# Layer-0 weights by output block, first tiles by input block, low-rank products at the change of layer

### Which function is being tuned?

```python
def reference(x, cond_8, ...):
    # layer 0: weights summed over 8 matrices with the row's 8 values, masked
    w_bot = einsum('bg,got->bot', cond_8, weight * mask)
    x = x + einsum('bnt,bot->bno', x, w_bot) + bias
    # layer 1: one expert (argmax), 512 hidden channels
    hidden = silu(x @ W_up[e] + b_up[e]) * (x @ W_gate[e] + b_gate[e])
    x = x + hidden @ W_down[e] + b_down[e]
    # layer 2: top 2 of 8 experts by softmax, and a shared one, 1024 hidden channels each
    mlp = lambda g, u, d: (gelu(x @ g) * (x @ u)) @ d
    x = x + w_1 * mlp(expert_1) + w_2 * mlp(expert_2) + mlp(shared)
    # layer 3: base weights plus a low-rank product (8 x rank 16) weighed by the row's values
    x = x + x @ W_base + b_base + 2 * lora(x, As, Bs, cond_8)
    return x
```

### What does the change do?

Layer 0's weights are laid out in HBM by output block, and come as two times four pieces of 256 KB (one block, two slices) with each block's half of the mask behind it. The transfers of the condition columns, the identity and row 0's x are started by ACT instead of SP. `sum_row0(m)` sums one output block at a time, 16 matmuls of 256 columns in all, into two banks; masking and splitting follow block by block. The routing is cut in two: the first expert of all rows before the first tile, the second behind tile 0.

Tiles 0 and 1 are multiplied over input block 0 first, both of them, then over block 1 (`up_block`); tile 4 likewise over block 0 first. On DVE the add and split of each block stand between the splits of the first two tiles' weights. All four low-rank products move to the change of layer: rows 0 and 1 ahead of `down(3)`, rows 2 and 3 behind it, into other banks. Row 1's layer 0 moves behind `down` of tile 13, and its sums, the softmax and base steps to later tiles. The last `down` of block 0 and of the whole kernel signals each output block for itself (`half_done`), and `add_block` waits for each.

```diff
-            return [acc_ps[:, 1, :], act_ps[:, 1, :], lin_ps[:, 1, :], act_ps[:, 1, :]][b]
+            return [aux_ps[:, 0, :], aux_ps[:, 1, :], act_ps[:, 1, :], lin_ps[:, 1, :]][b]
...
-            sp.dma_start(cols[:, :], cols_d).then_inc(cols_in, 16)
-            sp.dma_start(ident[:, :], ident_d).then_inc(ident_in, 16)
-            for g in range(E):
-                sp.dma_start(w0[:, g, :], w0_d[:, g, :]).then_inc(w0_in[g], 16)
-                if g == 1:
-                    sp.dma_start(x_row(x_flat, 0), x_d[0]).then_inc(x_in[0], 16)
-                if g == 5:
-                    sp.dma_start(mask[:, :], mask_d).then_inc(mask_in, 16)
...
+            for m in range(CB):
+                for q in range(PAIRS):
+                    sp.dma_start(w0[:, m, 2 * q:2 * q + 2, :], w0_d[:, m, 2 * q:2 * q + 2, :]).then_inc(w0_in[m][q], 16)
+                sp.dma_start(w0_half(mask[:, :], m), w0_half(mask_d, m)).then_inc(mask_in[m], 16)
             sp.wait_ge(expert_ready, 1)
...
+            def up_block(n, c, xh, xl):
+
+                hi, lo = w_hi[:, n % SPLIT, :], w_lo[:, n % SPLIT, :]
+                if c == 0:
+                    pe.wait_ge(w_hi_ready, n + 1)
+                    pe.wait_ge(w_lo_ready, n + 1)
+                    if n >= 2:
+                        pe.wait_ge(act_ready, n - 1)
+                product(act_ps[:, n % 2, :], hi, lo, [c * P], xh[c:c + 1], xl[c:c + 1], c == 0, c == CB - 1,
+                        act_done if c == CB - 1 else None)
+                if c == 0 and n >= 2:
+                    pe.wait_ge(hid_ready, n - 1)
+                product(lin_ps[:, n % 2, :], hi, lo, [D + c * P], xh[c:c + 1], xl[c:c + 1], c == 0, c == CB - 1,
+                        lin_done if c == CB - 1 else None)
...
-                if n == 1:
-                    pe.wait_ge(w3_lora_ready, 2)
+                if n == TILES1 + 1:
+                    pe.wait_ge(w3_lora_ready, 3)
...
-                            i == 0, i == SIZE[k] - 1, down_done if m == CB - 1 else None)
+                            i == 0, i == SIZE[k] - 1,
+                            down_done if m == CB - 1 else half_done if split_end else None)
...
-            def sum_row0():
+            def sum_row0(m):
                 for g in range(E):
-                    pe.wait_ge(w0_in[g], 16)
-                    pe.wait_ge(diag_ready, g + 1)
-                    mm = pe.matmul(acc_ps[:, 0, :], diag[:, g, :], w0[:, g, :], start=g == 0, stop=g == E - 1)
+                    if g % 2 == 0:
+                        pe.wait_ge(w0_in[m][g // 2], 16)
+                    if m == 0:
+                        pe.wait_ge(diag_ready, g + 1)
+                    mm = pe.matmul(acc_ps[:, m, 0:D], diag[:, g, :], w0[:, m, g, :], start=g == 0, stop=g == E - 1)
...
-            sum_row0()
+            sum_row0(0)
+            sum_row0(1)
             layer0(0, 0)
             layer0(0, 1)
-            for b in range(B - 1):
-                lora(b)
-
-            for n, k, i, layer, b, u in TILES:
+            for c in range(CB):
+                x_block(1, 0)(c)
+                for n in range(2):
+                    up_block(n, c, *x_parts(0))
+            down(0)
+
+            for n, k, i, layer, b, u in TILES[2:]:
                 if n == TILES1:
 
 
+                    lora(0)
+                    lora(1)
+                    down(n - 1)
+                    lora(2)
+                    lora(3)
+                    for c in range(CB):
+                        x_block(layer, b)(c)
+                        up_block(n, c, *x_parts(b))
+                else:
+                    up(n, *x_parts(b), x_block(layer, b) if i == 0 else None)
+                    down(n - 1)
+                if (layer, b, u, i) == (2, 0, 1, 2):
                     layer0(1, 0)
-                    down(n - 1)
                     layer0(1, 1)
-                    lora(B - 1)
...
+            act_e.dma_start(cols[:, :], cols_d).then_inc(cols_in, 16)
+            act_e.dma_start(ident[:, :], ident_d).then_inc(ident_in, 16)
+            act_e.dma_start(x_row(x_flat, 0), x_d[0]).then_inc(x_in[0], 16)
             act_e.wait_ge(zeros_ready, 1)
+            act_e.activation(primed[:, len(BLOCKS):], zeros[:, 0:1], ACT.Exp).then_inc(primed_ready, 1)
...
                 if n == TILES1 - 1:
+                    prime(1)
+                    copy_lora(0)
+                    copy_lora(1)
                     split_x(2, 0, 0)
                     split_x(2, 0, 1)
+                    copy_lora(2)
+                    copy_lora(3)
...
                 for c in range(CB):
+                    dve.wait_ge(*((half_done, 2) if c == 0 else (down_done, NT)))
...
             diagonals()
+            routing_first()
+            split_x0(0, 0)
+            mask_row0(0)
+            split_x0(0, 1)
+            split_w0(0, 0)
```

More of the change, by code:

```diff
@@ L406, in split_x0 @@
                     act_e.wait_ge(l0_done, (b - 1) * CB)
-                act_e.activation(x_row(x0_hi, b % 2), x_row(x_flat, b), ACT.Copy).then_inc(x_hi_ready[0], CB)
+                for c in range(CB):
+                    act_e.activation(x_part(x0_hi, b % 2, c), x_part(x_flat, b, c), ACT.Copy).then_inc(x_hi_ready[0], 1)
             def split_x(layer, b, c):
@@ L465, in _ @@
                     split_x(3, BLOCKS[k - 1][1], 0)
[L466 removed]
+                if k == 2 and i == 4:
                     split_x(1, 1, 0)
@@ L529, in routing @@
                 pick(1, r_cond2[:, :, :])
-                for q in range(2):
-                    routed(dve.tensor_scalar(expert_f[:, :, q], r_pick[:, q, :], -1.0, float(E), ALU.mult, ALU.add))
-                dve.tensor_copy(expert[:, :], expert_f[:, :, :].rearrange("p b u -> p (b u)")).then_inc(expert_ready, 1)
+                chosen(1)
             def routing_softmax():
@@ L589, in split_x, with mask_row0 @@
[L589 to L593 removed]
+            def mask_row0(m):
+                dve.wait_ge(mask_in[m], 16)
+                dve.wait_ge(w0_row0_done, m + 1)
+                dve.tensor_tensor(w0_half(w0_masked[:, :], m), acc_ps[:, m, 0:D], w0_half(mask[:, :], m),
+                                  ALU.mult).then_inc(w0_masked_ready, 1)
@@ new lines, in between @@
+                if k == 2:
+                    if i == 1:
+                        both(split_x0, 1)
+                    if i == 3:
+                        both(add_l0, 1)
+                    if i == 5:
+                        both(split_x, 1, 1)
+                    if i in (2, 4, 6, 7):
+                        sum_w0(2, (2, 4, 6, 7).index(i))
+                if k == 3 and i >= 1:
+                    sum_w0(2, 3 + i)
+                if k == 4 and i == 2:
+                    sum_w0(2, 7)
@@ L748, in _ @@
             add_block(len(BLOCKS) - 1)
-            split_x(3, B - 1)
+            for c in range(CB):
+                split_x(3, B - 1, c)
             add_l3((B - 2) * CB + 1, len(L3_PIECES))
```

284 lines of the change are left out of this document (147 added, 137 removed).

### What did one profiled run look like?

One profiled execution on the slowest core, in us unless ns is written; L12 is line 12 of the kernel. 1 busy time (PEld: TensorE's weight loads), 2 busy tenths in 40 slices (PEclk: granted clock), 3 DMA queues, 4 the chain that ended last, 5 costly groups with the idle time before them and its releaser, 6 DMA issues.

```text
span 507.8 us, 6580 instructions
## 1 busy us (share of the span) xinstructions
PE 497.8 (98%) x2159; PEld 404.9 (80%) x2159; DVE 343.7 (68%) x606; ACT 259.1 (51%) x402; POOL 0.2 (0%) x4
## 2 busy tenths in 40 slices
PE   8897999999999999999999999999999999999996
PEld 3675888888888888888888888888888888888885
DVE  6695687776766678676677756575675666655645
ACT  3654555455654454456665535355654555444541
POOL 0000000000000000000000000000000000000000
PEclk9998999999999999999999999999999999999999
DMA  8942133333232242233233333222333233231002
GB/s 269 398 138 59 68 93 98 101 105 102 94 94 94 94 124 83 84 95 95 91 115 103 95 104 97 90 94 93 95 93 100 88 122 96 93 94 32 1 0 83
DMA packets 20625, 51.65 MB, mean 102 GB/s; under 512 B 2928, under 2 KB 3568, under 8 KB 20592
## 3 DMA queue, kind: packets, MB, share of 16 engines
q1 hardware_dynamic: 20592, 51.24, 31.4%
HBM read 49.13 MB, written 2.10 MB: 101 GB/s over the span
## 4 chain that ended last, share of the span: by engine, by line
PE 94%; DVE 2%; DMA 1%; ACT 1%; issue 1%; SPq 0%; DVEq 0%
PE act_ps L259 10%; PE act_ps L261 10%; PE act_ps L260 10%; PE lin_ps L259 10%; PE lin_ps L260 10%; PE lin_ps L261 10%; PE acc_ps L259 10%; PE acc_ps L260 10%; PE acc_ps L261 10%; PE aux_ps L259 1%; PE aux_ps L260 1%; PE aux_ps L261 1%; PE acc_ps L307 1%; DMA w<-w_in 1%; DVE hid L610 1%
## 5 line engine op out<-in xcount | busy, mean ns | idle before, releaser
L608 DVE TENSOR_TENSOR hid<-lin_ps,act 128x512 f32<-128x512 f32 x96 | 66.4, 691 | 109.1 <-PE lin_ps L261 108.9
L599 DVE TENSOR_TENSOR w_lo<-raw,w_hi 128x384 fp32r<-128x384 f32 (+1 forms) x222 | 122.7, 553 | 1.4 <-ACT w_hi L381 1.4
L387 ACT ACTIVATE act<-act_ps 128x512 f32<-128x512 f32 x96 | 57.4, 598 | 124.6 <-PE act_ps L261 124.6
L393 ACT ACTIVATE hid_hi<-hid 128x512 fp32r<-128x512 f32 x112 | 70.8, 632 | 86.8 <-DVE hid L608 73.1
L381 ACT ACTIVATE w_hi<-raw 128x768 fp32r<-128x768 f32 x112 | 93.9, 838 | 0.0
L616 DVE TENSOR_TENSOR hid_lo<-hid,hid_hi 128x512 fp32r<-128x512 f32 x112 | 77.4, 691 | 23.8 <-ACT hid_hi L393 23.8
L259 PE MATMUL act_ps<-x_hi,w_hi 128*128 128x512 f32 x228 | 89.2, 391 | 3.1 <-ACT w L422 2.1
L261 PE MATMUL act_ps<-x_hi,w_lo 128*128 128x512 f32 x228 | 89.0, 390 | 0.0
L260 PE MATMUL act_ps<-x_lo,w_hi 128*128 128x512 f32 x228 | 88.9, 390 | 0.0
L259 PE MATMUL lin_ps<-x_hi,w_hi 128*128 128x512 f32 (+1 forms) x226 | 88.1, 390 | 0.0
L261 PE MATMUL lin_ps<-x_hi,w_lo 128*128 128x512 f32 (+1 forms) x226 | 88.0, 389 | 0.0
(11 more groups left out here) (78 smaller groups left out, 311.9 us busy)
## 6 DMA issues: line engine op xcount, KB each, us to landing
raw<-w_in SPq DMA_DIRECT2D x112, 384.0 KB, 3.0
w<-w_in SPq DMA_DIRECT2D x8, 256.0 KB, 5.6
x<-x_in SPq DMA_DIRECT2D x4, 512.0 KB, 5.7
out<-x SPq DMA_DIRECT2D x7, 256.0 KB, 3.7
mask<-mask_in SPq DMA_DIRECT2D x1, 256.0 KB, 5.8
base<-base_in SPq DMA_DIRECT2D x1, 256.0 KB, 7.8
out<-x SPq DMA_DIRECT2D x2, 128.0 KB, 2.0
lora_b<-lora_b_in SPq DMA_DIRECT2D x1, 128.0 KB, 5.6
```

The source lines that it names most:

```text
L387: act_e.activation(act[:, n % 2, :], act_ps[:, n % 2, :], func, bias=bias).then_inc(act_ready, 1)
L393: act_e.activation(hid_hi[:, n % 2, :], hid[:, n % 2, :], ACT.Copy).then_inc(hid_hi_ready, 1)
L599: ins = dve.tensor_tensor(w_lo[:, n % SPLIT, a:z], raw[:, n % RAW, a:z], w_hi[:, n % SPLIT, a:z].bitcast(F32), ALU.subtract)
L608: ins = dve.tensor_tensor(hid[:, n % 2, :], lin_ps[:, n % 2, :], act[:, n % 2, :], ALU.mult)
```

### What were the times without the change?

| | us |
|---|---|
| three runs | 508.44, 509.38, 509.86 |
| median | 509.38 |
| the profiled execution | 509.63 |
| its span in the profile | 507.8 |
| PE busy | 497.8 |
| DVE busy | 343.7 |
| ACT busy | 259.1 |

### What was expected?

TensorE, busy 98%, bounds the kernel; only the first 52 us and last 8 can be won. Gains of 3.7 us up to `down` of tile 4 and 0.6 at the end total 4.3, giving 505.2 us, range 503.2 to 507.4.

### What happened to the run time?

The edit saved 0.85% of the run time.

| | before | after |
|---|---|---|
| runs, us | 507.98 to 509.86 (5) | 503.56, 504.03, 504.11, 505.51, 506.02 |
| median | 509.38 | 504.11 |
| ratio of times | | 0.9915, 95% interval 0.9896 to 0.9934 |
| the profiled execution | 509.63 | 504.03 |
| its span | 507.8 | 502.2 |

A forecast was written before the change was run, and what follows sets the result against it.

The forecast's parts named there:

- the three places: PE waits near the start: row 0's sums (1.54 us), after layer 0 (already filled), change of layer (0.26, 0.62, 2.09 us).
- Sums by block: Row 0's weight sums: block 0 masked beside block 1's sums, layer 0 beginning at 13.1 us instead of 15.43.
- ACT's queue: Rival at the start: identity lands behind SP's weights, sums begin late, 513.4 us at worst; chance 0.05.
- The first tiles: Layer 0 to tile 1: PE gaps of 0.35, 1.0, 0.3, 1.3 and 0.25 us; `down` of tile 0 at 24.15.
- Change of layer: Around tiles 3 to 5: gaps of 0.3 and 0.3 us; the 2.09 us wait and the clock's 1.69 go.
- restart after gaps: Layer 0 to `down` of tile 4: 0.9 us the check on before lacked (51.1 against 52.00), added to the new sum.
- The copy: ACT's copy of row 3's low-rank product, behind tile 4, makes the 2.09 us wait before tile 5; moved ahead, it goes.
- The 1.69 for the clock: Tile 5's gate and up: 12 matmuls took 4.40 us instead of 2.71, lost to the lower clock after the wait.
- The end: Last row's layer 3: adding the last block half by half cuts its 0.96 us wait; gain 0.6 us.
- The clock drop: Rival: the clock drops in the new gaps between 14 and 45 us, costing 1.7 us, to 506.9; chance 0.13.
- DVE late: Rival in tiles 4 to 11: softmax, sums and routing delay DVE, costing 0.5 to 3 us, middle 507.0; chance 0.08.
- The blocks did overlap: Rival said they don't: the first mask stands behind the split of x, up to 2.3 us lost, 507.5; chance 0.06.

The follow-up runs named there:

- the other two sets: The changed kernel unaltered, run six times on each of two other chips: medians 505.16 and 505.12 us.
- a12_again: The changed kernel, unaltered, run six more times beside the kernel before: median 505.12 us.
- a3: The changed kernel with condition columns and identity started by SP ahead of the weights, x staying on ACT: 506.81 us.
- a7: The changed kernel with all its first transfers on SP, in the order in which they are wanted: 506.26 us.
- a4: The changed kernel with tile 0 multiplied over both input blocks before tile 1: 503.22 us.
- b1: The kernel before with ACT's copy of row 3's low-rank product moved ahead of tile 4's activation: 505.78 us.
- a1: The changed kernel with the copies of rows 2 and 3's low-rank products put back behind tile 4 on ACT: 506.69 us.
- a11_best: The changed kernel with tile 0 whole, row 0's low-rank product between its blocks, its scaling and copy and one weight sum moved: 505.40 us.
- a8: As a7, with row 0's low-rank product ahead of `down` of tile 0, its scaling and copy and one weight sum moved: 505.42 us.

### Why was the prediction right, and where not?

The forecast mechanism held: 505.2 was forecast, 504.1 measured, with 505.2 and 505.1 in the other two sets. Nothing new bounds the kernel, and each of the three places gave something. But no run took 505.2: it lies between the two groups of runs, and this the prediction did not see. That the medians of the other two sets fall on it is luck: the sum was 1.3 too long behind layer 0, as shown below, and in the two profiled executions of the upper group layer 0 came 1.4 and 2.0 later than it had it (14.50 and 15.08).

*Sums by block: right, by two errors that cancel.* Layer 0 was forecast at 13.1 and came at 13.04. The step said that the warm-up holds the PE to 5.07, that the first four passes cost 1.2 us more, and that no piece is late. In the profiled run the sums started 1.2 us late, for the identity, and no pass was slow. In a12_again the errors did not cancel: a late identity and slow passes together, t0 2 us later. The prediction's own sign of being wrong, diagonals starting after 4 us, did come true (5.82), and the time was right all the same, by luck. That masking beside the sums is what brings the gain was shown by undoing it (1.9 us).

*ACT's queue: the rival was there in a small size.* It was given 0.05 and a point, an identity landing just before 9 us; it was usable between 5.2 and 6.4. The sentence that set it aside, 64 KB that go out second, was wrong. The Trainium skill, "DMA: Bandwidth & Descriptors", section "Queues, rings and completion order", says that a DMA engine takes turns between its queues packet by packet; by that I had estimated tenths, and the trace shows 2.5 us more (4.65 from issue to use, 2.14 before), so the measurement decides against the estimate; what made the identity that late is not shown. The Trainium skill's section "Issuing engines are not separate DMA queues" on the same page, by which transfers started from several engines run on the same 16 DMA engines, agrees with a3: x, started first by ACT, put SP's first piece back from 5.00 or sooner (a7) to 7.00.

*The first tiles: right.* The forecast gaps of 1.0, 0.3, 1.3 and 0.25, in start-to-start measure, came out at 0.80, 0.22, 1.31 and 0.19 (17.14 − 14.98 is 2.16, less 6 × 0.226; and so on). `down` of tile 0 was forecast at 24.15 and came at 24.10. The price of the order by input block, 1.3, is real, and a4 shows that tile 0 whole would have cost 0.74 less.

*Change of layer: the mechanism right, one term mis-sized.* `down` of tile 4 was forecast at 45.6 and came at 44.25, and this is the whole error. The term is the 0.9 for "restart after gaps", added to the new sum because the check on before lacked it. The three waits of before were read rightly (0.42, 0.78 and 2.25 from start to start); the 0.9 is small slices beside them: about 0.1 at each first matmul behind a wait, 0.25 ahead of tile 4, the rest spread in hundredths. After has such slices as well, but added to the sum they were counted twice: where a wait ends when DVE is ready, a slice ahead of it only shortens the wait. The marks agree. `down` of tile 0, forecast without the 0.9, came at its time; from there to `down` of tile 4 it took 20.15 us, where the sum gives 20.55 without the 0.9 and 21.45 with it. The 0.3 I took ahead of `down` of tile 3, midway between its bounds of 0 and 0.6, was 0: the products there cover it. The two together are 1.2 of the 1.35.

*The copy: right, and the largest part of the gain.* b1 gives 3.6 us with this alone, 2.4 of it the wait's; a1 takes 2.4 away in its trace. The 1.69 for the clock was the profiled execution's: it is in the median of before, 32 of whose 56 runs have the lower mean clock, but it isn't bound to this wait, as a1 shows.

*The end: right.* 0.6 forecast; the wait fell from 0.96 to 0.29, by the trace.

*Rivals.* The clock drop was expected in a gap between 14 and 45 us, at 1.7 us and a chance of 0.13. In a12_again and a11_best it came earlier, ahead of the sums, at 1.7 us: the price was right, the place was not. In how many runs of the upper group it came is not shown, since seven of eight record a mean granted clock of 1.00. DVE late did not come: behind the 0.19 ahead of `down` of tile 1, which the walk had at 0.25, no wait of the PE for DVE stands before the end's 0.29. The blocks did overlap.

### What carries over to other kernels?

Where a wait's row names a copy that frees a bank, look at what stands ahead of that copy on its engine before planning anything larger: one line brought 3.6 us here, where the whole change brought 5.3. Work moved into an idle place is free only as far as it fits there (0.86 us in 1.04 in a8, in 0.55 in a11), and where it is taken away only that part is won which covered no other wait (half of it in both). Sum gaps in one measure, start to start, and add no restart to a gap that another engine ends; and of a start that scatters, read several executions before a term of one is carried into the sum.

### What did the runs show that was not expected?

- A transfer of 64 KB on ACT's queue, issued at 1.17 us beside SP's stream of weights, was usable 4.0 to 5.3 us later in the eight profiles with this arrangement; ahead of the stream on SP, with x behind it, it took 2.1 to 2.2.
- A PE wait of 2.09 us was followed by a granted clock of 0.50 in before and of 1.00 in a1_copies_behind.
- Nine warm-up matmuls took 3.44 to 4.02 us in executions of the same code, and 32 identical passes 7.14 to 7.23 or 8.8; of the slow executions one printed a granted clock of 1.00 throughout.
